# Graph network on one core: norms of sums finished on VectorE, shifts of wide attentions as ScalarE columns, new engine orders

**Trace summary.** The page is one execution under the profiler, slowest core; times in us unless marked ns, Lnnn a source line. Parts: engine busy times, 40 slices in busy tenths (PEclk is TensorE's granted clock), DMA queues, the critical chain, the costliest instruction groups (busy, mean ns, idle before and its releaser), DMA issues.

```text
span 3261.8 us, 46256 instructions
## 1 busy us (share of the span) xinstructions
PE 3165.6 (97%) x15136; PEld 2360.9 (72%) x15136; DVE 2132.5 (65%) x6818; ACT 2100.7 (64%) x3587; POOL 1682.5 (52%) x3832
## 2 busy tenths in 40 slices
PE   7999999999999999999999999999999999999998
PEld 5876767777776767767877767777667776876765
DVE  5685656667766676666775657765756665786556
ACT  6665556757766767757775567758557646775543
POOL 3156755454555454563457662363754663455662
PEclk9899999999999999999999999999999999999999
DMA  6000000010000000000000010000000001000000
GB/s 201 1 1 1 1 7 26 8 33 27 1 8 20 14 14 14 7 23 25 12 1 1 7 33 27 19 15 1 1 20 14 1 9 44 14 7 7 1 7 20
DMA packets 44163, 56.48 MB, mean 17 GB/s; under 512 B 4112, under 2 KB 33680, under 8 KB 43920
## 3 DMA queue, kind: packets, MB, share of 16 engines
q1 hardware_dynamic: 43920, 53.51, 5.1%
HBM read 45.11 MB, written 8.39 MB: 16 GB/s over the span
## 4 chain that ended last, share of the span: by engine, by line
PE 72%; ACT 9%; DVE 9%; POOL 8%; issue 2%; DMA 0%; SPq 0%; DVEq 0%; POOLq 0%; ACTq 0%
PE ring L879 62%; PE ring L874 8%; POOL norm_c L704 2%; POOL Z L730 1%; ACT Z L824 1%; DVE Z L1084 1%; ACT Z L808 1%; DVE stats L1062 1%; ACT Z L829 1%; DVE G L1165 1%; POOL norm_c L706 1%; ACT Z L819 1%; ACT L841 1%; POOL HX L753 1%; POOL HX L751 1%
## 5 line engine op out<-in xcount | busy, mean ns | idle before, releaser
L879 PE MATMUL ring<-HX,Z 128*128 128x257 f32 x3072 | 702.4, 382 | 10.5 <-ACT Z L819 8.0
L879 PE MATMUL ring<-Z,FW 128*128 128x512 f32 x1536 | 691.7, 593 | 1.2 <-ACT Z L786 1.1
L701 POOL TENSOR_TENSOR norm_c<-mv,c_eps 128x1 f32<-128x1 f32 x640 | 138.8, 217 | 1034.4 <-DVE mv L1064 902.0
L879 PEld LDWEIGHTS ring<-HX,Z 128*128 128x128 f32 x3072 | 575.4, 190 | 110.3 <-ACT Z L819 16.9
L778 ACT ACTIVATE G<-G,norm_c 128x256 f32<-128x256 f32 x384 | 229.5, 599 | 459.5 <-POOL norm_c L706 458.7
L879 PEld LDWEIGHTS ring<-Z,FW 128*128 128x128 f32 x1536 | 279.9, 190 | 281.3 <-issue 271.2
L704 POOL TENSOR_TENSOR norm_c<-norm_c,c_half 128x1 f32<-128x1 f32 x640 | 368.1, 575 | 0.0
L879 PE MATMUL ring<-FW,V 128*128 128x256 f32 x1536 | 362.8, 379 | 0.0
L730 POOL TENSOR_TENSOR Z<-Z,MT 128x512 f32<-128x512 f32 x256 | 291.5, 1167 | 137.3 <-ACT Z L812 137.3
L1154 DVE RECIPROCAL rden<-ring 128x1 f32<-128x1 f32 x640 | 103.1, 161 | 348.1 <-PE ring L879 346.8
L879 PEld LDWEIGHTS ring<-FW,V 128*128 128x128 f32 x1536 | 291.8, 190 | 39.7
(11 more groups left out here) (122 smaller groups left out, 6089.0 us busy)
## 6 DMA issues: line engine op xcount, KB each, us to landing
V<-in_adj SPq DMA_DIRECT2D x16, 1024.0 KB, 5.4
X<-in_x SPq DMA_DIRECT2D x64, 128.0 KB, 2.2
out<-G SPq DMA_DIRECT2D x64, 128.0 KB, 1.7
FW<-in_L_gnn_W SPq DMA_DIRECT2D x6, 1024.0 KB, 9.0
V<-in_L_gnn_W SPq DMA_DIRECT2D x16, 256.0 KB, 2.8
V<-in_L_gnn_attn SPq DMA_DIRECT2D x16, 256.0 KB, 3.1
W<-in_L_gnn_W SPq DMA_DIRECT2D x2, 512.0 KB, 7.8
s_row<-in_L_gnn_attn_w SPq DMA_DIRECT2D x6, 128.0 KB, 8.5
```

Source lines behind the costliest of these rows:

```text
L879: ins = pe.matmul(b, left, right, start=(k == 0), stop=(k == len(lhs) - 1))
```

**Timings so far.**

| what | value |
|---|---|
| time, median of three runs | 3265.41 us |
| the profiled execution, its time | 3263.56 us |
| its span, first to last instruction | 3261.8 us |
| mean granted TensorE clock | 0.992 |
| busy: TensorE / VectorE / ScalarE / GpSimd | 97% / 65% / 64% / 52% |
| the chain that ended last, share of TensorE | 72% |

**Task.**

```python
h = jnp.maximum(_layernorm(x, axis=-1), 0.0)
x = x + _L0_gnn_ref(adj, h, ...)      # GAT: 4 heads, then 1 head
h = jnp.maximum(_layernorm(x, axis=-1), 0.0)
x = x + _L1_gnn_ref(h, adj, ...)      # 3 layers, below
h = jnp.maximum(_layernorm(x, axis=-1), 0.0)
x = x + _L2_gnn_ref(h, adj, ...)      # one attention
h = jnp.maximum(_layernorm(x, axis=-1), 0.0)
x = x + _L3_gnn_ref(h, adj, ...)      # projections, dot-product attention, ELU
# a layer of _L1_gnn_ref:
si = x @ attn_w[l, :d]
sj = x @ attn_w[l, d:]
scores = si[:, :, None] + sj[:, None, :] + attn_b[l]
scores = jnp.where(scores >= 0, scores, 0.2 * scores)
scores = jnp.where(mask, scores, -jnp.inf)
attn = jax.nn.softmax(scores, axis=-1)
agg = jnp.einsum('bij,bjd->bid', attn, x)
h = layernorm(x + agg, g1[l], beta1[l])
ff = jax.nn.gelu(h @ W1[l] + b1[l], approximate=False) @ W2[l] + b2[l]
x = layernorm(h + ff, g2[l], beta2[l])
```

**Modification.** Norms of sums (`a0` to `a5`) become `spread` and `even`: GpSimd makes only the variance with epsilon and its power, and VectorE subtracts the mean and multiplies in one operation, in place. The other norms stay as they were. A wide attention's shift, so far two VectorE operations over four columns behind the last maximum, becomes `bend`: a ScalarE Prelu of one column behind each maximum, listed after that tile's `lift` and `veil`. All waits follow, and the strings in `MERGES` are new for every engine.

```diff
             do("max", m, i)
             do("lift", m, i)
             do("veil", m, i)
-        do("shift", m)
+            do("bend", m, i)
         do("mrow", m)
...
-            do("stat", k, t)
+            do("stat" if k[0] == "n" else "spread", k, t)
             for i in ((), (0,), (1,), (2, 3))[t]:
-                do("norm", k, i)
+                do("norm" if k[0] == "n" else "even", k, i)
...
-            do("norm", b, t)
+            do("even", b, t)
...
-            do("stat", b, t)
+            do("spread", b, t)
...
 MERGES = {
...
+                elif name == "spread":
+                    k, t = n
+                    c = norm_c[u]
+                    pool.wait_ge(*by("DVE", "spread", u, n, g))
+                    pool.tensor_tensor(c[:, 0, t:t + 1], mv[u][:, t, 1:2], c_eps[:, :], ALU.add).then_inc(s_pool, 1)
+                    pool.wait_ge(*by("POOL", name, u, n, g, "added"))
+                    pool.tensor_tensor(c[:, 1, t:t + 1], c[:, 0, t:t + 1], c_half[:, :], ALU.pow).then_inc(s_pool, 1)
...
+                elif name == "bend":
+                    m, t = n
+                    most, shift = (cols[u][:, m % 2, i, t:t + 1] for i in (0, 2))
+                    act.wait_ge(*by("DVE", "max", u, n, g))
+                    act.activation(shift, most, ACT.Prelu, bias=b_cols(u, m)[:, t:t + 1], alpha=SLOPE).then_inc(s_act, 1)
...
-                    b = begin(by("DVE", "shift", u, n, g))
+                    b = begin(by("ACT", "bend", u, (m, T - 1), g))
...
-                elif name == "stat":
+                elif name in ("stat", "spread"):
...
+                elif name == "even":
+                    k, t = n
+                    dve.wait_ge(*by("POOL", "spread", u, n, g))
+                    r = R1(u, t)
+                    dve.tensor_scalar(r, r, mv[u][:, t, 0:1], norm_c[u][:, 1, t:t + 1], ALU.subtract, ALU.mult
+                                      ).then_inc(s_dve, 1)
...
-                elif name == "shift" and HEADS <= n[0] < DOTS:
-                    m = n[0]
-                    most, low, shift = (cols[u][:, m % 2, i, :] for i in range(3))
-                    dve.wait_ge(*by("DVE", "max", u, (m, T - 1), g))
-                    dve.tensor_tensor(low, most, b_cols(u, m), ALU.add).then_inc(s_dve, 1)
-                    dve.wait_ge(*by("DVE", name, u, n, g, "low"))
-                    dve.scalar_tensor_tensor(out=shift, in0=low, scalar=SLOPE, in1=low, op0=ALU.mult,
-                                             op1=ALU.max).then_inc(s_dve, 1)
```

More of the change, by code:

```diff
@@ L218 @@
     "SP": {"load": (), "fetch": (), "projections": (), "store": ()},
-    "POOL": {"mask": ("ones1", "mask"), "stat": ("added", "root", "rstd"), "xbias": ("xbias",), "bias2": ("bias2",), "veil": ("veil",), "ones2": ("ones2",),
+    "POOL": {"mask": ("ones1", "mask"), "stat": ("added", "root", "rstd"), "spread": ("added", "root"), "xbias": ("xbias",), "bias2": ("bias2",), "veil": ("veil",), "ones2": ("ones2",),
              "sum": ("sum",), "fold3": ("scaled",), "hres": ("mul", "hres"), "x": ("mul", "x"), "unmask": ("unmask",)},
-    "ACT": {"maskT": ("maskT",), "norm": ("norm",), "turn": ("turn",), "values1": ("values1",), "lift": ("lift",),
+    "ACT": {"maskT": ("maskT",), "norm": ("norm",), "turn": ("turn",), "values1": ("values1",), "lift": ("lift",), "bend": ("bend",),
             "soft": ("soft",), "place": ("place",), "elu_exp": ("elu_exp",), "turn1": ("turn1",),
@@ L226 @@
             "hT", "haT", "h", "dots")},
-    "DVE": {"mask": ("edges",), "stat": ("stat", "moments"), "cols1": ("cols1",), "max": ("max",),
+    "DVE": {"mask": ("edges",), "stat": ("stat", "moments"), "spread": ("stat", "moments"), "even": ("even",), "cols1": ("cols1",), "max": ("max",),
             "shift": ("low", "shift"), "sub": ("sub",), "gather": ("inverse", "gather"), "elu": ("less", "elu"), "score": ("score",),
@@ L235 @@
 MERGES = {
[L236 to L284, removed]
@@ L285 @@
-    "PE": ("ajkdengpijklmnopqbcedbnohikfejxonmhbqhdginimbghqnkmqrqrxgekmatwuikpdabgkmpndbgdkvrvtqrgfbgfqvgfwqfwx"
-           "atpfajhfahvawxvacgancgahvusbgaxvsuliljiligjlirtsqbhsedwsqnrsrxundgqsjpmdvikwbhmvdqconjpqudcgfdcgfrhi"
-           "mdcgviurxlkonqubplcwnmabxtvukgarplvsewjnkioxtbfcaghlgervhgecadbfpgecalrfhwusidrvhgecadjnxfawmcbdfikp"
-           "wmrlnakhugjalvsruxtoqnwkjmhlifgcjmlhanwsbutxnjagcenardxgcuidgkbhedgbhnacaelojhansgbnxfwudidkjalcjxvg"
-           "eadcxgbfmicgrvechgtrqnheghtrqndbawdehdkghfgbmfdfcpfawfetfchfqhbecnotqhrnecghlaekjofxleipclbfiptgekjn"
-           "ipkmdwjnjihcjmdgjnahcuihsbhdgjhdjfeoqshlbnuoiklpjngqlprnlpmswxqjnmjswfpmqsbdnopuqsrduqopglkbeadpohkf"
-           "jmdqpnrwxtjmjivxgjlvukjokihvlmbokiptejosahtenrgsqxlmjnswqtxmjfwqdpsuvwarvtkopijlvsoxqnertwvkjhelsnpu"
-           "oejsquacadfsxgrsadpfwqdrwcprqvtrsvmwxitrsvgxtbcfuapwtrkvmhaodrsfmpwjikuwxlrkitukiopjnsiwpbdusnaopbde"
-           "cfaofhrafxbafdhbamkwfdcfprqegklnbepioktbtivgkaomcigmcghbdfcamohlfcahrefhsodfdbexsodficdrhcnwhdbchuac"
-           "wadxufacfdcrdafclifcfdaosvebtqshvujloahbdknmoqxrdkapnewkjlihfegcjlichnmgkpvokrolqoehvsbdigmhsjdignmp"
-           "jinlkwupivlsxqjwmndmkxniwmxnlmkqropmovsxijmiotbnikgnbplkpqgnmjlkfxiewjvlkabheondcgarxdkoaufbkhdgavkm"
-           "jnxtwkmqbvhlugsbinpdgjmsiwfxlrcgfeadprswhvaudxqrcthgsrfexwcavmhcqeqdqjqorqvpsudbwqvdpmroafdcbxuqvwhd"
-           "cmwrfxtcwvxecuwbdcafuwurdcdauvwurdhkedqvrqeprslfruvrfqwfspfutbagchfbmlawxfrmdaghcvjdfhdimkpbfdjoaukf"
-           "ahvjocuhinjgchdgmcdgctqvgchgtibhnbcgdpeqrfcgdxmafrswdxmavbcvwthvwtuqbcxvwbluachfgblmqegspfdbegnikplj"
-           "eofmalbgfeikpbgnmlbqkhgfedcrqpadovebcaduxwvrsateqprstuqofxbclmawvjcxleaonjcxlmqdgfcjpeqbhelobpmlojpm"
-           "vsaloljxefkitwrxuknqtgubkhfqtmgjhnalejnlkopiebntwxejqnljsfedfghikelifsghmndghamncdgjeheanknlgexfgikl"
-           "ifmxlolkbqblnolbsobpngbedachgnjmakxgadvbgimkxiefkbeoacbaonhutacfaxugtsfabgxmfbvgelchgcvgbufgalpkubfw"
-           "alpcebntgaxsurindpkmjwqovhmcdarompcdirwnlcmxifbgcdeqfjdounptctabsdgmnxabslwuvxsqjwlmpkiwrfotkuxqojkv"
-           "xtiwnrtxorulkruqrevwtavrsvpusguqurfuxustoabvpukatrvgedpqkbvqgedpvsijnpomtkqorfmkoptqjnmtkghqrvuwxkwt"
-           "ijnxwtusijvxwidukjnpolqomsloulojnlxqkmgbvlikpewtjkvquxojtcufptwuqkvlwmqkvlomjpiklvoupikloxljlnuliolp"
-           "blnsuipdmijfmxoikdmiosxvmoirwsdxfminmjwidnspmjoankhebglqcvxgerklomqfhklgebkafhlomjinhikdgnikmjplofik"
-           "mbhlwvasmprdofaehsjlonpaecjtaekpbaegchbvdadewkxbanmlgcrqxfuwtkripsngtbqcpfwdbqcehfdgrqsxfdwfbdausedh"
-           "ewvhacdhujdwfdaxujdgfxediecrrbwewhbwlkquvrwlxqcejgpqkloivurnxsodeafxswdxmkhqvdbghqvedsjoptcvujntkeda"
-           "ewxrtnswtaepuwnusutgjquqxsdgfeqrhcqrhdwnmsarxlgfesbaholkonmrixntmivmikomijxtfkokmqbplvswuxqjlvcxirvh"
-           "gutsahwrvautchgbfaufdsafdhgrucafrdhwusqvrdvxgrvxusadwrvaxucdgbfaxfesafedgrxcafredwxsqvrevtgrvtxsqegr"
-           "vthsqegbfdhsdahdahuwbfcdaxegrvstuqhgrvuqbfxuqsrxudwvwqcrwdxrx"),
@@ new lines @@
+    "SP": ("0111112200002220000100000011111111122222222221011111111100000000022222222220000000000111111111122222"
+           "222220000000000111111111120222222202200000000111112022220000"),
+    "POOL": ("0111000221102220012000000000002000012220020000002222211122221222212222111111110000011111100011000000"
+           "0000002222211111111111111111011010000000000222122110022001111022120111120022221111111100000000000000"
+           "0001111111111110000022111211220222222211111221222222000000000000002222002100220200012111222122222111"
+           "1111010011112211011002220000002000000001111111111111111111210222222222220202111111112211112200010102"
+           "0200022110101011001001011111111111111120000000000222200222000002222111112222222210000002222212222222"
+           "1111122221011122220000111100000100001112220000020200212121122220222220000000000000000000222221211111"
+           "1111011000011110010110000122220020010110002222222221122222222000000000000111000111001222221111111122"
+           "2222200000222021112222111112221111222221112022121222200002222000000000000000002111112222122200022220"
+           "0222220000000010011011000011111111122222111111112000000000000000000001111121111111222211112121221122"
+           "2220222220202020000000010000011111111111111111110000001111111111211222222201111100002222000000000220"
+           "2000000022221111121000000000000000000002222212222222111010022222001211212100011101000111111112202000"
+           "0000111111111111221111110112222222000022222000100101011000001111111222122111111120000001111111101111"
+           "2000011100022211200000220222000222200000222222222222222222220000022222200022000000000200220222222222"
+           "22222022002000000000000000002222222222220002222200000000000000"),
@@ new lines @@
+    "ACT": ("0101110000020221211100120000000001000022111101112110010001220112200200200111001102120212220000222200"
+           "0002211220000001112011001222020000022202221200221101002222222112222221001111222222110020100000002211"
```

(104 more changed lines are left out.)

34 lines of the change are left out of this document (removed).

**Effect.** Change in run time: +0.69%.

The kernel became slower: 3286.86 us (median of four runs, 3285.67 to 3292.03) against 3265.17 us of the kernel before beside it, a ratio of 1.0069 with a 95% interval of 1.0053 to 1.0085. The forecast was 3251 us, with a range up to 3271.

The account below looks back on a forecast made before the run. TensorE was taken to bound the kernel nearly everywhere, with only 96 idle us to win; a fifth off the waits in the middle saves 14 us, 3265.4 - 14 = 3251 us, range 3233 to 3271.

Parts of the forecast that it names:

- the 96 idle microseconds: TensorE's idle time, busy 3165.6 of 3261.8 us: 17 us in the first 60, 9.5 in the last 62, about 70 in the middle.
- If the waits in the middle shrink by a fifth, 14 us are saved: TensorE's waits in the middle, about 70 us: shrinking by a fifth takes 3265.4 us to 3251.
- a ScalarE queue lighter by 8%: ScalarE, on whose softmax and copy results TensorE mostly waits in the middle: its queue becomes lighter by 8%.
- forecast 170: ScalarE's busy time: loses 384 norm activations, 229.5 us, gains 320 column activations, some 57 us; 170 us less.
- the two waits the forecast named: TensorE's two largest waits in the middle for softmax and copy results of ScalarE, 11.2 and 8.0 us.
- VectorE's growth: VectorE loses shifts of 61.9 and 41.4 us, gains 384 operations, 165 us: up to 62 us more on 2132 busy.
- the sentence on the other side: Fuller VectorE releases products later and the new order packs worse; middle waits grow by a fifth, 3279 us; slower 0.23.
- 1 us sooner: A shift's latency: about 1 us shorter, 0.52 and 0.77 us against one activation of some 0.2.
- The norm's latency: A norm gets about 0.6 us shorter: two columns less, a VectorE operation instead of a 599 ns activation.
- 429 ns at most: The new VectorE norm on 128x256: a 128x512 operation of the same kind took 429 ns, an upper estimate; 165 us in all.
- 177 ns: The new ScalarE shift column: priced from a 128x2 copy of 177 ns, 320 of them some 57 us.
- 169: GpSimd's busy time: two columns of 224 and 217 ns fewer in each of 384 norms, 169 us less.

**Why the prediction was wrong.**

**The cause.** The change put new work on VectorE, whose extra time costs this kernel more than ScalarE's lighter queue gives back. The main part is the new norm's width: with it cut to one column in the kernel after, every order and wait kept, the time fell from 3286.86 to 3266.22 us, 20.6 of the 21.7 us lost. That is 0.29 us per microsecond by which VectorE got lighter (72.1); taken against the kernel before beside each of the two it is 18.3 us and 0.25. From the other side, 384 useless VectorE operations of the new norm's size, for which nothing waits, made the kernel before 30.5 us slower (3262.74 to 3293.24), 0.24 per microsecond by which VectorE's busy time grew (127.0). On ScalarE the same kinds of test gave 0.14 (11.3 us for 78.7, the old norm cut to one column in the kernel before) and 0.05 (9.3 us for 182.3, useless activations added to the kernel after). GpSimd's busy time moved along with VectorE's in both VectorE tests (29.3 us less, 13.8 more), and its price was not measured alone.

**The sum by parts.** With the columns alone (each shift of a wide attention as a ScalarE activation) in the old orders the kernel took 3277.03 us (ratio 1.0042), with columns and norms in the old orders 3293.54 (1.0091), and the change with its new orders has 1.0069. So both replacements lose, about 0.4 and 0.5%. That the new orders win back 0.2% is not sure, as the intervals of the last two ratios overlap. The split has a reserve: in the old orders the new steps were placed by the times of a trace, and a better place could make them cheaper. That is also why an undone part says little: with the norms alone put back in the new orders the kernel took 3297.59 us, with norms and shifts 3334.02.

**What bounds the kernel** was right in the main: TensorE, with the same products. The time between its matmuls' starts beyond the usual grew by 22.5 us, as much as the span. But the forecast counted only the 96 idle microseconds as open to change, and 14.2 of the 22.5 us stand in TensorE's busy time at the same 15136 instructions.

**The step that failed** is "If the waits in the middle shrink by a fifth, 14 us are saved", drawn from a ScalarE queue lighter by 8%. No row led from the 8% to the fifth. ScalarE did get lighter by 158.9 us (forecast 170), yet TensorE's idle time in the middle (without the first 60 and the last 62 us of the span) grew from 70.1 to 74.9 us: its waits there for ScalarE fell only from 51.6 to 48.1, and those for VectorE rose from 16.6 to 24.9. Of the two waits the forecast named, one rose from 11.2 to 20.6 us and the other fell from 8.0 to 2.2. Even with the new norm cut to one column, VectorE lighter than before and ScalarE 161.2 us lighter, the kernel took 3266.22 us: no gain was left to take.

**The charge that was left out.** VectorE's growth was foreseen within 2 us (up to 62, measured 60.5), yet priced at nothing in the sum, and stood only in the sentence on the other side, whose 3279 us lay outside the stated range. By the two prices measured it is worth 15 to 17 us. These prices are averages: with ScalarE's between 0.05 and 0.14 they would give the whole change anything from 8 us won to 9 us lost, and it lost 22. So the places matter beyond the amounts. The columns are the clearest case: alone they took 91.5 us off VectorE and put 56.2 on ScalarE, by the prices a gain, and cost 14.3 us. Each shift was even ready sooner (1.05 us behind the last maximum in the median, 1.96 before; forecast: 1 us sooner). What grew were TensorE's waits for ScalarE, 72.5 to 89.6 us in sum, while those for VectorE fell from 17.0 to 11.5. So the trace points to ScalarE's queue; whether the loss comes by the columns' own time or by the queue standing for each maximum (22 us in front of them) was not isolated.

**The norm's latency.** The forecast had it 0.6 us shorter and worth little. (Of the 4.6 us of waits that it put down to the norms of sums, 1.7 were for norms that did not change.) Matching the 384 norms through the traces, from the end of the moments to the normed tile took 2.11 us in the median before and 3.34 after: in the new orders the norm stands behind maxima and gathers in VectorE's queue, and starts 0.79 us after GpSimd's last column instead of 0.035. But that lateness is not the cause. With the old orders the median was 1.82 us, sooner than before, and the kernel slower still (3293.54 us); with the norm cut to one column it was 3.13 us, still late, and the loss was nearly gone.

**Sizes.** The new norm was taken at 429 ns at most and measured 455 in the mean: the median is 384, but some wait for GpSimd, up to 1337 ns. That VectorE's growth still came out at 60.5 us is partly luck, since the groups by themselves give 71 (174.5 more, 103.3 less) and overlaps with neighbours took the rest. The column was taken at 177 ns, from a copy without a bias operand, and measured 295; 94.1 us in all instead of 57. ScalarE came near its forecast by luck too: in the new orders it has 213 table loads (ACT_TABLE_LOAD, 1.283 us each) instead of 227, 18 us less, which no term of the sum held. The Trainium skill, in "ScalarE: Activation LUTs", section "What ACT_TABLE_LOAD costs", gives about 280 ns as the fixed part of an activation whose bias is a column; the traces agree (292 ns in the median). GpSimd lost 99 us instead of 169, because a removed column had overlapped with its neighbour (in the trace of before the second starts 0.14 us behind the first, which lasts 0.19), and the two columns that stayed became longer (217 to 241 and 575 to 613 ns).

**What to carry to other kernels.**

Price a move of work by both ends: what the receiving engine's microsecond costs can be measured with operations for which nothing waits, and what the giving engine's is worth by cutting the operation to one column with all waits kept. Where several engines with fixed in-order queues feed one that is 97% busy, the engine with the lower mean load is no free place: VectorE at 65% cost a quarter of every microsecond added. Such a price is an average over the places where the work stands, and does not carry over to operations in other places: by it the columns should have won, and they lost 14.3 us. Putting one part of a change back into an order that was packed for the whole tests the fit as much as the part.

**What the runs showed of the hardware.**

A VectorE operation that reads one tile and two columns from SBUF, as the new norm does, can be held by GpSimd, and hold it in turn. The timeline of the kernel after shows VectorE and GpSimd in the same seven microseconds (start, us, engine, line, operation):

```profile
967.69 0.69 DVE L1115 CUSTOM_DVE_ANT_0 V<-ring,MN 128x512 bf16<-128x512 f32 x1
968.30 0.08 DVE L1115 DVE_READ_ACCUMULATOR2_ANT cols<- 128x1 f32 x1
968.30 0.96 DVE L1084 TENSOR_SCALAR G<-G,mv,norm_c 128x256 f32<-128x256 f32 x1
969.18 0.15 DVE L1167 RECIPROCAL rden<-ring 128x1 f32<-128x1 f32 x1
...
970.45 1.09 DVE L1084 TENSOR_SCALAR G<-G,mv,norm_c 128x256 f32<-128x256 f32 x1
```

```profile
966.32 0.55 POOL L706 TENSOR_TENSOR norm_c<-norm_c,c_half 128x1 f32<-128x1 f32 x1
966.84 4.55 POOL L740 TENSOR_TENSOR Z<-Z,MT 128x512 f32<-128x512 f32 x4
971.35 0.24 POOL L704 TENSOR_TENSOR norm_c<-mv,c_eps 128x1 f32<-128x1 f32 x1
```

While four mask additions of 1.14 us each run on GpSimd, the norm takes 0.96 and 1.09 us in place of 0.38, and each time ends about 0.14 us behind an addition's end (969.26 behind 969.12, the end of the second addition at 1.14 us each; 971.54 behind 971.39, the end of the fourth). Reciprocals and maxima that read PSUM between them are not longer. Sixty of the 384 norms took over 450 ns, and each of these ends 145 to 154 ns behind the end of a GpSimd operation: 15 times of a mask addition, most often (26 times) of the multiplication that reads the normed tile (line 768). The sixty make 25 of the 27 us by which the mean of 455 stands above the median of 384 ns. The one-column form was never held (277 ns at most). The mask additions kept their length (1165 ns after, 1167 before), but GpSimd's first column behind a norm's moments (line 704) did not: 213 of the 384 end 44 to 51 ns behind the end of a new norm, and its median is 266 ns, against 189 with the norm on one column. The Trainium skill, in "SBUF — State Buffer", section "SBUF: two separate sides", describes a port pair that GpSimd shares with a VectorE operation that is in a two-port mode or has two inputs in SBUF; the first to come holds it for its whole instruction. The trace agrees with such a hold on these two rows; in which mode the norm runs it does not show.

The granted clock: in some stretches TensorE ran at the lower of its two levels for some microseconds. One such stretch of the kernel after, with what came before and after it, from the windows view (us, busy us of PE, PEld, DVE, ACT, POOL, granted clock, DMA share, GB/s):

```profile
586.60:603.70 17.10, 14.18 (x93) 11.79 (x91) 14.01 (x42) 15.00 (x32) 4.54 (x4) 1.00 0.17 54
603.70:610.50 6.80, 6.12 (x19) 5.06 (x20) 6.20 (x23) 4.97 (x10) 3.95 (x12) 0.50 0.09 24
610.50:617.30 6.80, 6.80 (x51) 6.39 (x50) 5.56 (x23) 5.87 (x12) 4.33 (x15) 1.00 0.00 0
```

TensorE had been busy 14.18 of 17.10 us when the clock fell to 0.50 of full (1.2 GHz). Such stretches sum to 50.8 us before and 62.6 after, and the excess between matmuls within them to 25.4 and 31.7 us: some 6 us of the loss lie there. That the added waits brought these stretches about is our reading; no run shows it.
